# Turning the rectified rows of six graphs per layer on VectorE instead of TensorE and ScalarE

## The diff under test

For the graphs at places 0 to 5, VectorE takes the place of TensorE's turning matmuls and ScalarE's copies. It writes 32x32 blocks, turned, from the rows `o` to the turned buffer inside `T8`: one instruction takes 32 partitions (nodes of one quarter of each tile) and 32 features of all eight tiles, 256 elements per partition, and there are sixteen per graph. They stand in VectorE's list after `weights(i - 1, 1)` and before `beside(i + 1)`, and wait for both halves of the rectified rows. The graphs at places 6 and 7 are turned as before. The ring has six uses per graph in place of eight there, and `batch_statistics` waits on a semaphore for the last two graphs only.

```diff
--- before.py
+++ after.py
@@ -1556,7 +1556,7 @@
         uses = [(0, k) for k in kinds[2:6]] + [(0, "c0")]
         for i in range(B):
             later = [(i + 1, k) for k in kinds] if i + 1 < B else []
-            uses += later[0:2] + ([(i - 1, "r0"), (i - 1, "r1")] if i > 0 else []) + later[2:4 if i + 2 == B else 6]
+            uses += later[0:2] + ([(i - 1, "r0"), (i - 1, "r1")] if i + 1 == B else []) + later[2:4 if i + 2 == B else 6]
         uses += [(B - 1, k) for k in ("r0", "y0", "y1", "r1")]
         use_number = {u: n for n, u in enumerate(uses)}
 
@@ -1678,9 +1678,6 @@
                         project(i - 1, "r1")
                         if not final:
                             ahead_sums(t, ahead, o[B % 2], adjT[B % 2], range(3, AHEAD_IN_LAYER))
-                    elif 0 < i < B - 1:
-                        project(i - 1, "r0")
-                        project(i - 1, "r1")
                     if i + 1 < B:
                         for kind in kinds[2:4 if i + 2 == B else 6]:
                             project(i + 1, kind)
@@ -1741,7 +1738,7 @@
                     if i + 1 < B:
                         for half in range(2):
                             z_copy(i + 1, half)
-                    if 0 < i < B:
+                    if i == B - 1:
                         for half in range(2):
                             turned_copy(i - 1, half)
 
@@ -1822,8 +1819,18 @@
                     v.tensor_tensor(nrm[:, 4, ts], nrm[:, 3, ts], K["mask"][:, tile:tile + HB], ALU.mult).then_inc(w_ready, 1)
 
                 def batch_statistics(i, half):
-                    dve.wait_ge(rT_ready, i * 2 + half + 1)
+                    if i >= B - 2:
+                        dve.wait_ge(rT_ready, (i - B + 2) * 2 + half + 1)
                     v.bn_stats(K["bnpart"][:, i * 2 + half, :], turned(T8, seq[i])[:, half * HALF:(half + 1) * HALF])
+
+                def turned_rows(i):
+
+                    dve.wait_ge(r_ready, 2 * i + 2)
+                    rT = turned(T8, seq[i]).rearrange("p (t n) -> p t n", n=P)
+                    for a in range(0, P, 32):
+                        for f in range(0, D, 32):
+                            v.transpose(rT[f:f + 32, :, a:a + 32], o[i % 2][a:a + 32, :, f:f + 32])
+                    dve.drain()
 
                 def row_compare(q):
                     g, jb = rows[q]
@@ -1866,6 +1873,8 @@
                         if i > 0:
                             weights(i - 1, 0)
                             weights(i - 1, 1)
+                        if 0 < i < B - 1:
+                            turned_rows(i - 1)
                         if i + 1 < B:
                             beside(i + 1)
                         if i > 0:
```

## The program it belongs to

```python
def _sage(x, adj, Wr, Wx, b, mf):
    deg = jnp.clip(jnp.sum(adj, axis=-1, keepdims=True), 1.0, None)
    agg = jnp.einsum('bij,bjd->bid', adj, x) / deg
    out = agg @ Wr + x @ Wx + b
    nrm = jnp.maximum(jnp.linalg.norm(out, axis=-1, keepdims=True), NORM_EPS)
    return out / nrm * mf[..., None]

def _bn(x, g, b):
    m = jnp.mean(x, axis=(0, 1))
    v = jnp.var(x, axis=(0, 1))
    return (x - m) * jax.lax.rsqrt(v + BN_EPS) * g + b

h1 = _bn(jax.nn.relu(_sage(x, adj_d, Wr1, Wx1, b1, mf)), g1, be1)
h2 = _bn(jax.nn.relu(_sage(h1, adj_d, Wr2, Wx2, b2, mf)), g2, be2)
h3 = _bn(jax.nn.relu(_sage(h2, adj_d, Wr3, Wx3, b3, mf)), g3, be3)
xc = jnp.concatenate([h1, h2, h3], axis=-1) * mf[..., None]
return (xc @ Wl + bl) * mf[..., None]
```

## Where the time went without the edit

| | before |
|---|---|
| time, median of 3 runs | 1183.94 us |
| profiled execution: time, span | 1185.53 us, 1183.8 us |
| TensorE matmul busy | 1103.9 us (93%) |
| VectorE busy | 778.4 us (66%) |
| ScalarE busy | 611.5 us (52%) |
| TensorE busy, layer two, 590.7 to 745.5 us | 150.81 of 154.80 us |
| TensorE busy, layer three, 757.0 to 905.6 us | 144.58 of 148.60 us |
| VectorE busy in the same two stretches | 77.86 and 81.73 us |

### One profiled run, no edit

How to read it: one execution, slowest core, us unless ns; L and a number is a source line. 1 busy time by engine, 2 the same in 40 slices (tenths; PEclk the granted TensorE clock), 3 DMA queues, 4 the chain that set the end, 5 groups by cost and what they waited for, 6 DMA issues and landing times. The chain is left out here.

```text
span 1183.8 us, 26605 instructions
## 1 busy us (share of the span) xinstructions
PE 1103.9 (93%) x9529; PEld 902.7 (76%) x9529; DVE 778.4 (66%) x2839; ACT 611.5 (52%) x1616; POOL 113.0 (10%) x127
## 2 busy tenths in 40 slices
PE   4899979998799999999999999999998999998998
PEld 4899956766489999999699999699998555544454
DVE  5899667868767777776554454564555565657973
ACT  3788756777657777774323434233235433333350
POOL 2333100000000000000000000242240101100000
PEclk9999978997799999999999999999999999999999
DMA  8956402211157777773457571555765165636911
GB/s 323 353 219 275 152 14 34 34 26 22 29 230 286 285 281 271 269 285 151 143 226 282 201 298 55 197 195 197 285 266 212 73 259 202 251 142 246 376 36 54
DMA packets 105529, 228.90 MB, mean 193 GB/s; under 512 B 34545, under 2 KB 53169, under 8 KB 105393
## 3 DMA queue, kind: packets, MB, share of 16 engines
q1 hardware_dynamic: 104672, 227.07, 51.9%
q10 hardware_dynamic: 720, 0.07, 0.0%
HBM read 185.70 MB, written 37.75 MB: 189 GB/s over the span
## 5 line engine op out<-in xcount | busy, mean ns | idle before, releaser
L1628 PE MATMUL k_ps_back<-lay_z,k_otheradj 128*128 128x128 f32 x1024 | 117.0, 275 | 0.0
L1628 PEld LDWEIGHTS k_ps_back<-lay_z,k_otheradj 128*128 128x128 f32 x1024 | 115.6, 192 | 0.0
L1701 ACT ACTIVATE lay_junk<-k_rows 128x128 bf16<-128x128 f32 x128 | 37.7, 295 | 109.0 <-DVEq L1811 109.0
L1628 PE MATMUL k_ps_mid<-lay_z,k_keepadj 128*128 128x128 f32 x768 | 87.7, 275 | 0.0
L1628 PEld LDWEIGHTS k_ps_mid<-lay_z,k_keepadj 128*128 128x128 f32 x768 | 86.7, 192 | 0.0
L1786 DVE TENSOR_TENSOR k_rows<-k_ps_front,k_vec 128x512 f32<-128x512 f32 x32 | 22.1, 691 | 91.2 <-PE k_ps_front L1621 90.9
L343 PE MATMUL att_acc<-att_rhs,att_adjT 128*128 128x130 f32 x512 | 61.7, 285 | 14.5 <-DMA att_adjT<-in_adj_cols 13.8
L343 PEld LDWEIGHTS att_acc<-att_rhs,att_adjT 128*128 128x128 f32 x512 | 61.0, 201 | 14.9 <-issue 14.9
L1756 POOL TENSOR_TENSOR k_low<-k_vec,k_mask 128x256 f32<-128x256 f32 x32 | 21.6, 675 | 515.3 <-DVEq L1801 511.7
L1248 PE MATMUL k_ps_front<-fuse_z,k_otheradj 128*128 128x129 f32 x512 | 61.9, 275 | 0.0
L1248 PE MATMUL k_ps_front<-fuse_z,k_keepadj 128*128 128x129 f32 x512 | 61.9, 275 | 0.0
(11 more groups left out here) (321 smaller groups left out, 2561.5 us busy)
## 6 DMA issues: line engine op xcount, KB each, us to landing
k_keepadj<-in_adj_cols SPq DMA_DIRECT2D x28, 1024.0 KB, 10.0
k_keepadj<-keptT SPq DMA_DIRECT2D x12, 2048.0 KB, 11.4
k_otheradj<-keptT SPq DMA_DIRECT2D x12, 2048.0 KB, 10.9
att_adjT<-in_adj_cols SPq DMA_DIRECT2D x16, 1024.0 KB, 7.7
k_otheradj<-in_adj_cols SPq DMA_DIRECT2D x16, 1024.0 KB, 10.0
keptT<-k_keepadj SPq DMA_DIRECT2D x16, 1024.0 KB, 4.9
keptT<-k_otheradj SPq DMA_DIRECT2D x16, 1024.0 KB, 5.1
k_keepadj<-in_adj_cols SPq DMA_DIRECT2D x8, 2048.0 KB, 10.4
```

The costliest lines, as they stand in the source:

```text
L1628: mm = t.matmul(acc[i % 2][k][:, ib % HB, :], adjT[i % 2][:, jb, ib * P:(ib + 1) * P], zz[i % 2][:, jb, :], start=(jb == 0), stop=(jb == N ...
L1701: a.activation(junk[:, ib, :], o[i % 2][:, ib, :], ACT.Square, accum_out=nrm[:, 0, ib:ib + 1])
```

## On the chip

The edit cost 0.88% of the run time.

| | before | after |
|---|---|---|
| time, median of four runs of each | 1185.14 us | 1197.37 us |
| ratio, 95% interval | | 1.0088 [1.0072, 1.0105] |
| profiled execution: time, span | 1185.53, 1183.8 us | 1195.44, 1193.7 us |
| TensorE matmul busy | 1103.9 us | 1100.4 us |
| VectorE busy | 778.4 us | 862.7 us |

The change made the kernel 0.9% slower by this ratio, which comes from the fast runs; the medians above are 1.0% apart. They have one more run than those shown above.

A forecast was written before the change was run, and what follows sets the result against it. The prediction took TensorE to set the pace, at 20.97 us per graph in layer three. Its terms, -12.8 + 4 + 9 us, came to about nothing, so it forecast 1185 us, with 1173 to 1200 as the range.

The forecast's parts named there:

- the likeliest side: Whole kernel: slower by over 0.2% at chance 0.48, against faster by over 0.2% at 0.36 and within 0.2% at 0.16.
- The sum itself: Whole kernel: -12.8 us off TensorE, 4 and 9 us given back, about nothing in all.
- what TensorE is spared: TensorE's turning matmuls, 1.07 us per graph, leave its list for twelve graphs: 12.8 us off the path.
- what VectorE's loop gives back: VectorE's chain per graph, about 20.9 us against TensorE's 19.9: about 4 us given back over three graphs of each layer.
- The price of a transpose: One VectorE transpose of 32 partitions by 256 elements: estimated 0.44 us, 7.1 us for a graph's sixteen.
- the case of 0.55 us each: VectorE's transposes at 0.55 us each: kernel time about 1197 us; no chance of its own given.
- the transposes overlap at 0.34 us: Strongest way to the other side: VectorE's transposes overlap, cost 0.34 us each, VectorE keeps up: 1175 us; no own chance.
- The seventh graph: VectorE about 4.5 us later to the sums feeding TensorE's turning before its second half of sums, each layer: 9 us back.

## Afterwards

### Why the prediction was right and wrong

The prediction put 1185 us as the likeliest, 1173 to 1200 as the range, and slower as the likeliest side (0.48). The kernel took 1197.37 us against 1185.14, in the range and on that side, but 12 us from the likeliest case. The sum itself came to about nothing, so the side is no success of the sum. One term of it, what TensorE is spared, was too large, one, what VectorE's loop gives back, too small, and a term for TensorE's clock was missing.

- The main cause of the slower time: in each layer the sixteen transposes for the sixth graph delay VectorE just where TensorE's list waits for its results, in front of the last graph's second half of sums. TensorE stood idle there for 5.33 and 6.55 us in place of 1.34 and 1.35. With the transposes of that graph alone the kernel took 1199.21 us; with those of the other five alone 1183.85 us. With the turning matmuls that wait, and the copies and statistics behind them, moved behind the last sums, and all transposes kept, it took 1187.28 us.
- The price of a transpose, estimated at 0.44 us: measured 436 ns, sixteen in 7.18 us. Right. So the case of 0.55 us each, for which the prediction had about 1197 us, did not happen, though its time did; nor did the transposes overlap at 0.34 us. The Trainium skill, page "VectorE: DVE Perf Modes", section "The three transpose paths", has 311 ns for 128x128 of bf16, turned in 32x32 blocks. An estimate from it, if each of the 128 further elements takes one cycle of the 0.96 GHz under "Specifications" there, is 444 ns; the trace, 436 ns for 256 elements of float32 on 32 partitions, agrees.
- What TensorE is spared, put at 1.07 us per graph and 12.8 us: too large. 1.07 us is the time from the first start to the last end of eight matmuls, whose tail overlaps the next group. Start to start the period went from 20.97 to 20.15 us. With the transposes left out the first six graphs of layer three took 4.98 us less: 0.83 us each, 10.0 us for twelve.
- VectorE's loop (its chain of work for one graph), put at 20.9 us with 4 us given back: right in kind, too small in size. In layer two the loop is 20.47 us (transposes at 693.47 and 713.94) and 1.7 us was given back (5.0 spared, 3.28 gained). In layer three it is 21.74 us (850.02 and 871.76) and 6.2 us was given back (5.0 spared, 1.20 lost); with TensorE's turning put back as well, the period there was still 21.73 us. The difference of the layers is three VectorE instructions that lie beside GpSimd's work, shown below; that was read from rows and not tried by itself. It is also what 20.9 us left out: it was added up from a round of layer three in which a wait of 2.28 us for a row transfer kept two of the three clear of GpSimd.
- The seventh graph, put at 4.5 us per layer and 9 in all: as a wait this was right, as the whole cost it was not. VectorE came to the seventh graph's outputs 4.5 us later in layer two and 5.75 us later in layer three, counted from the start of the last graph's sums. The waits went from 1.34 to 5.33 us in layer two and from 1.35 to 6.55 in layer three, 9.2 us more. The step that failed is that these were taken as the whole cost: behind each, TensorE ran at 0.50 of its clock for a while, which took 0.96 us more for the turning in each layer and 1.07 and 1.57 us more for the sums, 4.6 us in all. The prediction had no term for the clock.
- The sum as forecast, -12.8 + 4 + 9, is about nothing; as measured by the two traces it is -10.0 + 7.9 + 9.2 + 4.6 - 0.2 (what is left over at the ends), 11.5 us.

A part of VectorE's loop in layer three, from the trace after the change, with GpSimd's instructions beside it (columns: start us, length us, engine, instructions):

```profile
839.85 1.15 DVE L1777 TENSOR_SCALAR k_h<-k_T,lay_col 128x1024 f32<-128x1024 f32 x1 [0.22 <-issue]
840.59 0.99 POOL L1756 TENSOR_TENSOR k_X<-k_X,k_low 128x256 f32<-128x256 f32 x1
...
844.97 0.88 POOL L1753 TENSOR_TENSOR k_low<-k_vec,k_mask 128x256 f32<-128x256 f32 x1
845.30 1.10 DVE L1838 TENSOR_SCALAR k_T<-k_low 128x1024 fp8e5<-128x1024 f32 x1
...
846.32 0.69 DVE L1815 TENSOR_SCALAR lay_nrm<-lay_nrm 128x4 f32<-128x4 f32 x1
```

And from the kernel before, the graph that the prediction read; GpSimd's work for it had ended at 841.07:

```profile
842.01 0.69 DVE L1831 TENSOR_SCALAR k_T<-k_low 128x1024 fp8e5<-128x1024 f32 x1 [2.28 <-DMA k_low<-in_adj_rows]
842.62 0.16 DVE L1818 TENSOR_SCALAR lay_nrm<-lay_nrm 128x4 f32<-128x4 f32 x1
```

The three VectorE instructions take 0.81, 0.69 and 0.16 us in layer two, where GpSimd has no work: 0.34 + 0.41 + 0.53, about 1.28 us per graph, which is the difference of 21.74 and 20.47. The Trainium skill, page "GPSIMD Engine Reference", section "Specifications", says that GpSimd's ways to SBUF are shared with VectorE; that fits these rows, and no run here took GpSimd's work away.

### What to carry to other kernels

Before work is moved from the engine that sets the pace to one that is half idle, write down the other engine's chain for one round, waits for third engines included, and compare it with the new, shorter round; a busy share of 66% said nothing of a chain of 20.5 to 21.7 us in a round of 20.15. Look at the last rounds by themselves: there the order of the lists is another, and one late result stopped the fast engine for 5.3 and 6.6 us, and its clock was lower behind that. Where only one round is hurt, leave that one as it was: five graphs in place of six gave back all of the loss (1183.85 us), though hardly more: in layer three the transposes still cost more than they spared.

### What the runs showed of the hardware

- VectorE's transpose of 32 partitions by 256 float32 elements took 432 to 442 ns in all 192 cases, and sixteen in a row 7.18 us, so 449 ns from one to the next: there was no overlap. VectorE's 128-element operations, 344 ns each, followed one another closer than that: four in 1.13 us.
- TensorE's idle stretches ahead of the seventh graph's turning, 4.06 to 6.55 us in three kernels, were each followed by 2 us of work at 0.50 of its clock. In the kernel with the turning moved, waits of 1.49 and 2.68 us, each behind a stretch with little work, were followed by 0.56 for 3.9 us and 0.50 for 4.1 us. With waits of 0.81 and 0.55 us the clock stayed at 1.00. Behind a wait of 2.20 us at the end of layer three it was 0.60 to 0.64 in the kernels before and after and 1.00 in the one with five graphs.
- Beside GpSimd's float32 multiplications and additions of 128x256, VectorE's `tensor_scalar` of 1024 columns took 1.15 us in place of 0.81, one that writes fp8 1.10 us in place of 0.69, and one of four columns 0.69 us in place of 0.16.
